# Second layer's node stage: one statistics instruction per tile, scaling on ScalarE, the residual added three tiles at a time

## Chip, cores and metric

One core of one Trainium2 chip. The metric is the device time of the whole kernel in microseconds; lower is better.

## What is computed

A two-layer graph network with a layer norm ahead of each layer, over 12,500 nodes of 128 numbers and 200,000 edges. Cut to what matters:

```python
h = jnp.maximum(_layernorm(x, axis=-1), 0.0)
x = x + tanh(h @ Wn_w + Wn_b + (aggr @ Wg_w + Wg_b))   # layer 0; aggr: sum over edges of gated h
h = jnp.maximum(_layernorm(x, axis=-1), 0.0)           # (x - mean) / sqrt(var + 1e-5), then relu
x = x + node_repr                                      # layer 1: attention over edges, plus h @ loop_weight
```

The stage changed here stands between the layers. It finishes layer 0 for every node (product, tanh, residual), normalises the result into the second `h`, and computes what layer 1 needs of each node: the row of `h`, two scores, and the "basis" `x + h @ loop_weight`.

## The kernel before

The kernel is a row of stages with a barrier between them; each engine has its own list of instructions, and semaphores order the lists. The 12,500 nodes are padded to 98 tiles of 128 rows, and `stage_nodes1` takes them in 14 groups of `G` = 7 tiles, 128 x 896 numbers a group. `k.rows` (`sum_rows` in the trace) stays in SBUF for all 98 tiles. Most buffers (`p_x`, `p_pre`, `p_act_in`, `p_sq`, `p_h`, `p_aT`, `p_basis`) have two slots, and group g uses slot g mod 2. The loops are written with a step for two groups, its first turn unrolled.

The stage has two passes.

**First pass.** SyncE loads `pre` and `x` of group g once `x1s` says that group g - 2 has been added (L1390 to L1392). TensorE transposes the rows and multiplies by `wg`; ScalarE copies the transposes out of PSUM (L1514) and takes the tanh (L1518). VectorE's `prepare` (L1411) adds `pre` to the product. Its `centre` adds `x` (L1415), sums each row (L1417), scales the sum to a negative mean (L1419), and subtracts the mean in place (L1421). ScalarE squares the centred rows (L1525), and VectorE's `spread` (L1429) sums the squares, one group later. VectorE's order is prepare(g), centre(g - 1), spread(g - 2). After the last group come one small scaling (L1434), ScalarE's square root (L1530) and a reciprocal (L1436), each over 128 x 98.

**Second pass.** For each group VectorE's `scale` writes `p_h` in one instruction (L1442). Its `finish` (L1444 to L1456) writes `p_basis` with seven `scalar_tensor_tensor` (L1449), one a tile, and copies the scores with six small ones (L1455). TensorE transposes `p_h` (L1496) and multiplies by 130 columns (L1504). ScalarE issues the stage's stores and copies the transposes: `copy2(g)` waits for `hs`, issues the store of `p_h` (L1534) and copies (L1537); `store(g)` issues the stores of `p_basis` (L1541) and of the scores (L1544). ScalarE's order is copy2(g), store(g - 1). `scale(g)` waits for `h_out`, that is for the landing of the store of group g - 2, which frees its slot; VectorE's order is scale(g + 1), finish(g - 1).

The first layer has its own node statistics at L449 to L463 and its own scaling at L1145; they are the nearest relatives of what the change puts into this stage.

Of the kernel before, what the change touches and what calls it, by code (L numbers as in the profile page):

```python
# [24 lines left out]
P = 128  # L25
# [1306 lines left out]
def stage_nodes1(nc, k, x):  # L1332
# [4 lines left out]
    with ExitStack() as ctx:  # L1337
# [4 lines left out]
        sq = c.sb("p_sq", [P, 2, G, D])  # L1342
# [3 lines left out]
        sums = c.sb("p_sums", [P, 4, TILES])  # L1346
# [4 lines left out]
        turned, copied, mult, prepared, gates, x1s, link, centred, squared, varied = (  # L1351
            c.sem("p_" + s) for s in ("turned", "copied", "mult", "prepared", "gates", "x1s", "link", "centred",
                                      "squared", "varied"))
        noted, rooted, hs, turned2, copied2, looped, basics, taken = (
            c.sem("p_" + s) for s in ("noted", "rooted", "hs", "turned2", "copied2", "looped", "basics", "taken"))
# [13 lines left out]

        def of(n, g):  # L1370
            return sums[:, n, bass.ds(g * G, G)]

        def wide(ap):
            return bc(ap.unsqueeze(2), [P, G, D])
# [31 lines left out]
        def _(dve):  # L1406
# [6 lines left out]
            def centre(g, s, i):  # L1413
                dve.wait_ge(gates, g + 1)
                dve.tensor_tensor(rows_of(g), act_in[:, s], xg[:, s], ALU.add).then_inc(x1s, 1)  # L1415
                dve.wait_ge(x1s, g + 1)
                dve.tensor_reduce(of(0, g), rows_of(g), AX, ALU.add).then_inc(link, 1)  # L1417
                dve.wait_ge(link, 2 * g + 1)
                dve.tensor_scalar(of(1, g), of(0, g), -1.0 / D, None, ALU.mult).then_inc(link, 1)  # L1419
                dve.wait_ge(link, 2 * g + 2)  # L1420
                dve.tensor_tensor(rows_of(g), rows_of(g), wide(of(1, g)), ALU.add).then_inc(centred, 1)  # L1421
                if not (isinstance(g, int) and g == 0):
                    spread(g - 1, 1 - s)

            def spread(g, s):

                dve.wait_ge(squared, g + 1)
                dve.sem_inc(noted, 1)
                dve.tensor_reduce(of(2, g), sq[:, s], AX, ALU.add).then_inc(varied, 1)  # L1429

            in_pairs(dve, prepare, centre)
            spread(GROUPS - 1, 1)
            dve.wait_ge(varied, GROUPS)
# [3 lines left out]
            dve.wait_ge(varied, GROUPS + 2)  # L1437

            def scale(g, s, i):
                wait(dve, turned2, g - 1)  # L1440
                wait(dve, h_out[s], 16 * i)
                dve.scalar_tensor_tensor(h[:, s], rows_of(g), 0.0, wide(of(2, g)), ALU.max, ALU.mult).then_inc(hs, 1)  # L1442

            def finish(g, s, i):  # L1444
                dve.wait_ge(looped, g + 1)
                wait(dve, b_out[s], 16 * i)
                for t in range(G):
                    part = psL[:, t // 3, (t % 3) * (D + 2):(t % 3 + 1) * (D + 2)]
                    dve.scalar_tensor_tensor(basis[:, s, t], part[:, 0:D], sums[:, 1, bass.ds(g * G + t, 1)],  # L1449
                                             k.rows[:, bass.ds(g * G + t, 1), :].squeeze(1),  # L1450
                                             ALU.subtract, ALU.add).then_inc(basics, 1)
                for a, n in ((0, 3), (3, 3), (6, 1)):
                    part = psL[:, a // 3, 0:n * (D + 2)].rearrange("p (t d) -> p t d", t=n)
                    for m in range(2):
                        mv = dve.tensor_copy(k.node_scores[:, m, bass.ds(g * G + a, n)], part[:, :, D + m])  # L1455
                mv.then_inc(taken, 1)  # L1456

            def step(i):
                for s in range(2):
                    g = 2 * i + s  # L1460
                    if not (isinstance(g, int) and g == GROUPS - 1):
                        scale(g + 1, 1 - s, i + s)
                    if not (isinstance(g, int) and g == 0):
                        finish(g - 1, 1 - s, i if s else i - 1)
            scale(0, 0, 0)
            repeat(dve, PAIRS - 1, step)
            step(PAIRS - 1)
            finish(GROUPS - 1, 1, PAIRS - 1)

# [40 lines left out]
        def _(act):  # L1510
# [5 lines left out]
            def gate(g, s, i):  # L1516
                act.wait_ge(prepared, g + 1)
                act.activation(act_in[:, s], act_in[:, s], ACT.Tanh).then_inc(gates, 1)  # L1518
                if not (isinstance(g, int) and g == 0):
                    square(g - 1, 1 - s)  # L1520

            def square(g, s):
                act.wait_ge(centred, g + 1)
                wait(act, varied, g)
# [3 lines left out]
            square(GROUPS - 1, 1)  # L1528
            act.wait_ge(varied, GROUPS + 1)
            act.activation(sums[:, 3], sums[:, 0], ACT.Sqrt).then_inc(rooted, 1)  # L1530

            def copy2(g, s, i):
                act.wait_ge(hs, g + 1)
# [5 lines left out]
            def store(g, s, i):  # L1539
                act.wait_ge(basics, G * g + G)  # L1540
# [6 lines left out]
            in_pairs(act, copy2, store)  # L1547
# [508 lines left out]
```

## Time and profile before

| | |
|---|---|
| Median of 3 runs | 5182.68 us (5175.19 to 5184.73) |
| The profiled execution | 5207.29 us; its span is 5205.7 us |
| PE busy | 3672.9 us, 71% of the span |
| POOL busy | 3522.0 us, 68% |
| DVE busy | 3334.5 us, 64% |
| ACT busy | 2664.3 us, 51% |

Times in the trace count from the span's start. "Busy" is the time in which an engine had an instruction at work. ACTq and SPq rows are DMA issues of ScalarE's and SyncE's lists. In a timeline the columns are start, duration, engine, line, operation, output and input, count, and in brackets the idle time before it and what ended it; a row with a count above one is a run of such instructions merged.

### The profile page before, as it was taken

Reading aid. Unit: us, or ns where it says so; the run is one execution under the profiler, and the core shown is the slowest. Engines: PE = TensorE matmul, PEld = TensorE weight load, DVE = VectorE, ACT = ScalarE, POOL = GpSimd, SP = SyncE. Lnnn points to the kernel's source line nnn. Section 1 sums busy time; section 2 is a strip of 40 time slices with the busy share of each in tenths; the row PEclk is TensorE's granted clock in tenths of the full one; section 3 lists DMA queues with packets and bytes.
Section 4 is the critical chain, followed back from the end, with each engine's and each line's share of the span. In section 5 each row is a group of like instructions: output and inputs, shape, how many; then the busy total and the mean of one; then the engine's idle time right before and its main releaser. Section 6 shows DMA issues by size and latency. Waiting matters only on the chain. (4 is left out here: it accounts for less than half of the span.)

```text
span 5205.7 us, 114388 instructions
## 1 busy us (share of the span) xinstructions
PE 3672.9 (71%) x23652; PEld 2753.4 (53%) x23757; DVE 3334.5 (64%) x10133; ACT 2664.3 (51%) x6780; POOL 3522.0 (68%) x3736
## 2 busy tenths in 40 slices
PE   1386667788778878886765477777777777777774
PEld 1265555666666666665664344444444444444442
DVE  6276557888787878887346555555555555555555
ACT  0141113444444434443762277777777777777774
POOL 2177777777777777777860477777777777777770
PEclk8598888999999999999996655555555555555555
DMA  4786437876787656665654533333333333333334
GB/s 117 143 195 150 101 95 178 209 190 168 186 207 199 173 161 171 168 167 149 183 162 112 113 78 77 78 81 75 76 75 76 75 76 79 75 75 76 75 77 108
DMA packets 581960, 654.34 MB, mean 126 GB/s; under 512 B 95392, under 2 KB 513047, under 8 KB 581621
## 3 DMA queue, kind: packets, MB, share of 16 engines
q1 hardware_dynamic: 395183, 391.56, 30.8%
q0 software_dynamic: 109344, 227.28, 17.2%
q10 hardware_dynamic: 77094, 32.50, 2.6%
q14 instruction: 311, 2.55, 0.2%
q8 instruction: 28, 0.46, 0.0%
HBM read 459.58 MB, written 191.43 MB: 125 GB/s over the span
## 5 line engine op out<-in xcount | busy, mean ns | idle before, releaser
L1210 POOL DMA_INDIRECT message_rows<-m_rows,m_place x1664 | 1686.7, 1014 | 565.6 <-issue 467.8
L1646 POOL DMA_INDIRECT g_rows<-h_rows,g_place x1664 | 1595.2, 959 | 584.7 <-issue 407.2
L1815 PE MATMUL g_ps<-g_rows,g_member 128*128 128x129 f32 x3328 | 1200.7, 495 | 427.6 <-ACT g_member L1885 231.0
L1815 PEld LDWEIGHTS g_ps<-g_rows,g_member 128*128 128x128 f32 x3328 | 833.1, 311 | 719.3 <-issue 333.1
L1119 ACT COPY m_rows<-m_ps_rows 128x512 f32<-128x512 f32 x416 | 243.5, 585 | 1367.8 <-DMA message_rows<-m_rows,m_place 962.9
L1885 ACT ACTIVATE g_member<-g_away,g_weight,g_minus 128x128 f32<-128x128 f32 x1664 | 820.0, 493 | 60.4
L1747 DVE SCALAR_TENSOR_TENSOR acc<-acc,g_shrink,g_ps 128x129 f32 x1664 | 577.9, 347 | 362.6 <-DVE acc L1747 196.2
L1056 PE MATMUL m_ps_sum<-m_back,m_match 128*128 128x128 f32 x4992 | 664.0, 283 | 110.9 <-DVE sum_rows L939 51.8
L1056 PEld LDWEIGHTS m_ps_sum<-m_back,m_match 128*128 128x128 f32 x4992 | 595.7, 193 | 138.3 <-DVE sum_rows L939 75.3
L1880 ACT ACTIVATE g_away<-iota,dst_cols 128x128 f32<-128x128 f32 x1664 | 644.4, 387 | 0.0
L1040 PE MATMUL m_ps_rows<-node_rows,m_member 128*128 x3328 | 517.5, 303 | 148.9 <-issue 136.0
L939 DVE TENSOR_TENSOR sum_rows<-sum_rows,m_ps_sum 128x128 f32 x1248 | 357.7, 287 | 337.6 <-PE m_ps_sum L1056 120.6
L1707 DVE TENSOR_REDUCE g_top<-g_ps_v 128x4 f32<-128x512 f32 x416 | 287.8, 692 | 440.8 <-PE g_ps_v L1795 407.6
L1040 PEld LDWEIGHTS m_ps_rows<-node_rows,m_member 128*128 128x128 f32 x3328 | 438.6, 206 | 201.0 <-issue 200.5
L1127 ACT ACTIVATE m_match<-iota,m_back 128x128 f32<-128x128 f32 x1248 | 409.6, 393 | 71.0 <-PE m_ps_sum L1056 68.1
L1025 PE MATMUL m_ps_both<-base,ident 128*128 128x392 f32 x832 | 412.3, 580 | 0.0
L1020 PE MATMUL m_ps_count<-m_hot,allb 128*128 128x98 bf16 x1664 | 149.1, 214 | 300.2 <-DVE m_hot L899 265.2
L1795 PE MATMUL g_ps_v<-g_table,g_pick 48*128 48x128 bf16 x1664 | 252.0, 305 | 100.4 <-ACT g_table L1856 77.7
L909 DVE TENSOR_TENSOR m_chosen<-m_hot,m_ps_both 128x456 f32<-128x456 bf16 x416 | 260.6, 627 | 40.3 <-PE m_ps_both L1030 38.9
L1020 PEld LDWEIGHTS m_ps_count<-m_hot,allb 128*128 128x128 bf16 x1664 | 93.6, 101 | 357.3 <-issue 244.8
L1795 PEld LDWEIGHTS g_ps_v<-g_table,g_pick 48*128 48x128 bf16 x1664 | 141.9, 127 | 240.8 <-issue 240.8
L895 DVE TENSOR_SCALAR m_member<-m_wide,iota_p 128x512 f32<-128x512 bf16 x416 | 207.4, 499 | 89.7 <-DMA m_high<-item_high 67.8
(283 smaller groups left out, 4753.3 us busy)
## 6 DMA issues: line engine op xcount, KB each, us to landing
m_back<-message_rows SPq DMA_DIRECT2D x416, 387.0 KB
m_wide<-item_dst SPq DMA_DIRECT2D x416, 128.0 KB
g_wide<-item_dst SPq DMA_DIRECT2D x104, 512.0 KB
message_rows<-zero SPq DMA_DIRECT2D x350, 129.0 KB, 8.2
m_high<-item_high SPq DMA_DIRECT2D x416, 87.0 KB
message_rows<-m_rows,m_place POOLq DMA_INDIRECT x1664
g_rows<-h_rows,g_place POOLq DMA_INDIRECT x1664
p_pre<-pre_rows SPq DMA_DIRECT2D x14, 448.0 KB, 3.9
```

Source lines behind the costliest of these rows:

```text
L939: dve.tensor_tensor(mine, mine, total[:, s, q], ALU.add).then_inc(added, 1)
L1025: pe.matmul(rank, k.ident[:], bc(k.base[:, s].unsqueeze(1), [P, W, TILES]), start=True, stop=False)
L1040: mm = pe.matmul(ps_rows[:, s, t, :], member[:, s, t, :], k.u[:, bass.ds(tiles[t], 1), :].squeeze(1), start=True, stop=True)
L1056: mm = pe.matmul(total[:, r % 2, q], match[:, r % 2, 2 * q + j], chunks[:, r, 2 * q + j, 0:D], start=(j == 0), stop=(j == 1))
L1127: op = act.activation(match[:, r % 2, n], k.iota[:], ACT.Abs, scale=-1.0, bias=chunks[:, r, n, D:D + 1])
L1210: pool.indirect_dma_start(k.table_d[:], bass.IndirectOffsetOnAxis(place[:, r, t:t + 1], 0), rows[:, r, t, :], None).then_inc(landed[r], 16)
L1646: pool.indirect_dma_start(rows[:, r, j, 1:D + 2], None, k.h1_d[:], bass.IndirectOffsetOnAxis(place[:, r, j:j + 1], 0)).then_inc(row_in[r], 16)
L1747: dve.scalar_tensor_tensor(acc, acc, shrink[:, r % 2, j:j + 1], ps[:, j % BANKS, 0:D + 1], ALU.mult, ALU.add).then_inc(added, 1)
L1795: mm = pe.matmul(ps_v[:, q % 2, t * P:(t + 1) * P], pick[:, QUAD * q + t], table[:, s], start=False, stop=(t == QUAD - 1))
L1815: pe.matmul(ps[:, j % BANKS, 0:D + 1], member[:, j % SLOTS], rows[:, r, j, 0:D + 1], start=True, stop=True).then_inc(summed, 1)
L1880: act.activation(away[:, j % 2], k.iota[:], ACT.Abs, scale=-1.0, bias=k.dst_col[:, bass.ds(it, 1)]).then_inc(distances, 1)
L1885: act.activation(member[:, j % SLOTS], away[:, j % 2], ACT.Relu, scale=minus[:, s, j:j + 1], bias=weight[:, s, j:j + 1]).then_inc(members, 1)
```

## The change

In the first pass, `centre` keeps L1415 and replaces the row sum, the mean and the subtraction by seven `bn_stats`, one a tile, which give each row's moments in six numbers. ScalarE's square and VectorE's `spread` go. `k.rows` stays uncentred. After the last group, six small VectorE instructions over 128 x 98 turn the moments into variance plus epsilon; ScalarE takes the root; two more VectorE instructions give a rate and an offset for each row.

In the second pass, `scale` moves from VectorE to ScalarE: seven `activation` (Relu with the row's rate and offset) a group. It stands at the head of `copy2(g)`, as scale(g + 1), ahead of the store of group g. `finish` adds the residual with three `tensor_tensor`, over 3, 3 and 1 tiles. ScalarE's order after `scale` is as before: copy2(g), store(g - 1).

```diff
-                dve.tensor_reduce(of(0, g), rows_of(g), AX, ALU.add).then_inc(link, 1)
-                dve.wait_ge(link, 2 * g + 1)
-                dve.tensor_scalar(of(1, g), of(0, g), -1.0 / D, None, ALU.mult).then_inc(link, 1)
-                dve.wait_ge(link, 2 * g + 2)
-                dve.tensor_tensor(rows_of(g), rows_of(g), wide(of(1, g)), ALU.add).then_inc(centred, 1)
-                if not (isinstance(g, int) and g == 0):
-                    spread(g - 1, 1 - s)
+                for t in range(G):
+                    at = bass.ds(g * G + t, 1)
+                    st = dve.bn_stats(moments[:, at, :].squeeze(1), k.rows[:, at, :].squeeze(1))
+                st.then_inc(rated, 1)
...
-            dve.tensor_scalar(sums[:, 0], sums[:, 2], 1.0 / D, EPS, ALU.mult, ALU.add).then_inc(varied, 1)
+            dve.wait_ge(rated, GROUPS)
+            dve.tensor_tensor(spreads[:, 0], moments[:, :, 1], moments[:, :, 4], ALU.add).then_inc(varied, 1)
+            dve.tensor_tensor(spreads[:, 1], moments[:, :, 1], moments[:, :, 4], ALU.subtract).then_inc(varied, 1)
+            dve.wait_ge(varied, 2)
+            dve.tensor_tensor(spreads[:, 2], spreads[:, 1], spreads[:, 1], ALU.mult).then_inc(varied, 1)
+            dve.wait_ge(varied, 3)
+            dve.tensor_tensor(spreads[:, 1], moments[:, :, 2], moments[:, :, 5], ALU.add).then_inc(varied, 1)
+            dve.wait_ge(varied, 4)
+            dve.scalar_tensor_tensor(spreads[:, 2], spreads[:, 2], D / 4.0, spreads[:, 1], ALU.mult, ALU.add).then_inc(varied, 1)
+            dve.wait_ge(varied, 5)
+            dve.tensor_scalar(spreads[:, 1], spreads[:, 2], 1.0 / D, EPS, ALU.mult, ALU.add).then_inc(varied, 1)
             dve.wait_ge(rooted, 1)
-            dve.reciprocal(sums[:, 2], sums[:, 3]).then_inc(varied, 1)
+            dve.reciprocal(rate[:, 0], spreads[:, 3]).then_inc(centred, 1)
+            dve.wait_ge(centred, 1)
+            dve.scalar_tensor_tensor(rate[:, 1], spreads[:, 0], -0.5, rate[:, 0], ALU.mult, ALU.mult).then_inc(centred, 1)
...
-                for t in range(G):
-                    part = psL[:, t // 3, (t % 3) * (D + 2):(t % 3 + 1) * (D + 2)]
-                    dve.scalar_tensor_tensor(basis[:, s, t], part[:, 0:D], sums[:, 1, bass.ds(g * G + t, 1)],
-                                             k.rows[:, bass.ds(g * G + t, 1), :].squeeze(1),
-                                             ALU.subtract, ALU.add).then_inc(basics, 1)
                 for a, n in ((0, 3), (3, 3), (6, 1)):
                     part = psL[:, a // 3, 0:n * (D + 2)].rearrange("p (t d) -> p t d", t=n)
+                    dve.tensor_tensor(basis[:, s, a:a + n], part[:, :, 0:D], k.rows[:, bass.ds(g * G + a, n), :],
+                                      ALU.add).then_inc(basics, 1)
...
-                act.activation(sq[:, s], rows_of(g), ACT.Square).then_inc(squared, 1)
...
+            act.wait_ge(centred, 2)
+
+            def scale(g, s, i):
+                wait(act, turned2, g - 1)
+                wait(act, h_out[s], 16 * i)
+                for t in range(G):
+                    at = bass.ds(g * G + t, 1)
+                    op = act.activation(h[:, s, t], k.rows[:, at, :].squeeze(1), ACT.Relu, scale=rate[:, 0, at], bias=rate[:, 1, at])
+                op.then_inc(hs, 1)
 
             def copy2(g, s, i):
+                if not (isinstance(g, int) and g == GROUPS - 1):
+                    scale(g + 1, 1 - s, i + s)
                 act.wait_ge(hs, g + 1)
                 act.dma_start(group(hv, g)[:, :, 0:D], h[:, s]).then_inc(h_out[s], 16)
                 act.wait_ge(turned2, g + 1)
```

## Rows read from the trace of the kernel before

**Rows 1.** Busy time in four windows: first pass, join, second pass, attention

```profile
core 0: us, PE busy (x) PEld busy (x) DVE busy (x) ACT busy (x) POOL busy (x), PEclk, DMA share, GB/s
2707.70:2819.00 111.30, 58.11 (x294) 54.44 (x294) 71.74 (x79) 36.92 (x41) 0.00 (x0) 0.67 0.42 116
2819.00:2826.10 7.10, 0.00 (x0) 0.00 (x0) 5.42 (x8) 2.58 (x4) 0.00 (x0) 0.50 0.00 1
2826.10:2912.30 86.20, 51.89 (x294) 46.17 (x294) 47.00 (x196) 12.67 (x14) 0.00 (x0) 0.80 0.73 150
2912.30:5195.00 2282.70, 1624.69 (x7081) 1062.05 (x7185) 1310.32 (x4207) 1619.67 (x4060) 1595.40 (x1665) 0.50 0.32 78
```

**Rows 2.** What VectorE waited for, first pass (us in total, times, longest)

```profile
DVE p_act_in L1411 <- DMA p_x<-in_x: 26.6, 12, 3.4
```

**Rows 3.** The timeline of one group of the first pass, DVE and SPq

```profile
2749.10 1.09 DVE L1411 TENSOR_TENSOR p_act_in<-p_psG,p_pre 128x896 f32<-128x896 f32 x1 [2.10 <-DMA p_x<-in_x]
2750.10 1.08 DVE L1415 TENSOR_TENSOR sum_rows<-p_act_in,p_x 128x896 f32 x1
...
2751.82 0.51 SPq L1392 DMA_DIRECT2D p_x<-in_x  x1
...
2756.92 1.09 DVE L1411 TENSOR_TENSOR p_act_in<-p_psG,p_pre 128x896 f32<-128x896 f32 x1 [2.06 <-DMA p_x<-in_x]
```

**Rows 4.** What VectorE waited for, second pass

```profile
DVE p_h L1442 <- DMA h_rows<-p_h: 23.9, 11, 4.4
```

**Rows 5.** The timeline of the second pass: first store, a steady group, the end

```profile
2827.25 0.39 ACTq L1534 DMA_DIRECT2D h_rows<-p_h  x1
...
2832.60 1.09 DVE L1442 SCALAR_TENSOR_TENSOR p_h<-sum_rows,p_sums 128x896 f32<-128x896 f32 x1 [4.38 <-DMA h_rows<-p_h]
...
2853.35 0.38 ACTq L1541 DMA_DIRECT2D basis_rows<-p_basis  x1
...
2854.57 0.94 ACTq L1534 DMA_DIRECT2D h_rows<-p_h  x1
2855.61 0.91 ACT L1537 COPY p_aT<-p_psT 128x896 f32<-128x896 f32 x1 [4.82 <-PE p_psG L1504]
...
2861.53 1.09 DVE L1442 SCALAR_TENSOR_TENSOR p_h<-sum_rows,p_sums 128x896 f32 x1 [2.43 <-DMA h_rows<-p_h]
...
2895.09 1.09 DVE L1442 SCALAR_TENSOR_TENSOR p_h<-sum_rows,p_sums 128x896 f32<-128x896 f32 x1 [2.64 <-DMA h_rows<-p_h]
...
2900.37 1.90 DVE L1449 SCALAR_TENSOR_TENSOR p_basis<-p_psG,p_sums,sum_rows 128x128 f32<-128x128 f32 x7 [1.99 <-PE p_psG L1504]
```

**Rows 6.** The timeline of VectorE at the end of the first pass

```profile
2814.48 1.09 DVE L1417 TENSOR_REDUCE p_sums<-sum_rows  x1
...
2817.93 1.08 DVE L1415 TENSOR_TENSOR sum_rows<-p_act_in,p_x 128x896 f32<-128x896 f32 x1
2819.05 1.09 DVE L1417 TENSOR_REDUCE p_sums<-sum_rows 128x7 f32<-128x896 f32 x1
...
2826.13 1.09 DVE L1442 SCALAR_TENSOR_TENSOR p_h<-sum_rows,p_sums 128x896 f32<-128x896 f32 x1
```

**Rows 7.** The timeline of the first layer's last group of statistics, and after

```profile
73.17 1.45 DVE L449 BATCH_NORM_STATS2 sum_rows<-sum_rows 128x6 f32<-128x128 f32 x7 [1.69 <-DMA sum_rows<-in_x]
...
77.58 0.26 DVE L463 SCALAR_TENSOR_TENSOR sum_rows<-e_spreads,sum_rows 128x98 f32<-128x98 f32 x1
```

**Rows 8.** The timeline of one group of the first layer's scaling on ScalarE

```profile
277.17 1.65 ACT L1145 ACTIVATE sum_rows<-sum_rows 128x128 f32<-128x128 f32 x4
```

**Rows 9.** One instruction's duration in ns (min/median/max): such an activation; PSUM added to SBUF

```profile
L1145 ACT ACTIVATE sum_rows<-sum_rows x98: 477/480/493, 177.9 to 367.1; 128x128 f32<-128x128 f32 x98
...
L947 DVE TENSOR_TENSOR sum_rows<-m_ps_sum,sum_rows x25: 410/680/693, 186.0 to 380.8; 128x512 f32<-128x512 f32 x24, 128x256 f32<-128x256 f32 x1
```

**Rows 10.** Stores of the second pass by line (KB each, median us to landing)

```profile
h_rows<-p_h ACTq DMA_DIRECT2D x14, 448.0 KB, 6.2
basis_rows<-p_basis ACTq DMA_DIRECT2D x14, 448.0 KB, 3.1
```

More of the change, by code:

```diff
@@ L1341, in stage_nodes1 @@
         act_in = c.sb("p_act_in", [P, 2, G, D])
-        sq = c.sb("p_sq", [P, 2, G, D])
+        moments = c.sb("p_moments", [P, TILES, 6])
         h = c.sb("p_h", [P, 2, G, D])
@@ L1345, in stage_nodes1 @@
         basis = c.sb("p_basis", [P, 2, G, D])
-        sums = c.sb("p_sums", [P, 4, TILES])
+        spreads = c.sb("p_spreads", [P, 4, TILES])
+        rate = c.sb("p_rate", [P, 2, TILES])
         psT = c.ps("p_psT", [P, 8, P])
@@ L1350, in stage_nodes1 @@
         x_in = [c.sem("p_x_in0"), c.sem("p_x_in1")]
[L1351 to L1355, printed above, removed]
+        turned, copied, mult, prepared, gates, x1s, rated, varied, rooted, centred = (
+            c.sem("p_" + s) for s in ("turned", "copied", "mult", "prepared", "gates", "x1s", "rated", "varied", "rooted",
+                                      "centred"))
+        hs, turned2, copied2, looped, basics, taken = (
+            c.sem("p_" + s) for s in ("hs", "turned2", "copied2", "looped", "basics", "taken"))
         h_out = [c.sem("p_h_out0"), c.sem("p_h_out1")]
@@ L1368, in rows_of @@
             return k.rows[:, bass.ds(g * G, G), :]
[L1370 to L1374, printed above, removed]
         def in_pairs(eng, one, other):
@@ L1425, in spread @@
[L1425 to L1429, printed above, removed]
-            in_pairs(dve, prepare, centre)
-            spread(GROUPS - 1, 1)
-            dve.wait_ge(varied, GROUPS)
-            dve.tensor_scalar(sums[:, 0], sums[:, 2], 1.0 / D, EPS, ALU.mult, ALU.add).then_inc(varied, 1)
-            dve.wait_ge(rooted, 1)
-            dve.reciprocal(sums[:, 2], sums[:, 3]).then_inc(varied, 1)
@@ L1437, in _ @@
[L1437 to L1442, printed above, removed]
+                for t in range(G):
+                    at = bass.ds(g * G + t, 1)
+                    st = dve.bn_stats(moments[:, at, :].squeeze(1), k.rows[:, at, :].squeeze(1))
+                st.then_inc(rated, 1)
@@ L1459, in step @@
                 for s in range(2):
[L1460 to L1468, printed above, removed]
+                    finish(2 * i + s, s, i)
+            repeat(dve, PAIRS, step)
         @block.tensor
@@ L1518, in gate @@
                 act.activation(act_in[:, s], act_in[:, s], ACT.Tanh).then_inc(gates, 1)
[L1519 to L1524, printed above, removed]
-                act.activation(sq[:, s], rows_of(g), ACT.Square).then_inc(squared, 1)
-            in_pairs(act, copy, gate)
-            square(GROUPS - 1, 1)
-            act.wait_ge(varied, GROUPS + 1)
-            act.activation(sums[:, 3], sums[:, 0], ACT.Sqrt).then_inc(rooted, 1)
+            in_pairs(act, copy, gate)
+            act.wait_ge(varied, 6)
+            act.activation(spreads[:, 3], spreads[:, 1], ACT.Sqrt).then_inc(rooted, 1)
+            act.wait_ge(centred, 2)
[6 more added lines that the diff above has]
+                op.then_inc(hs, 1)
             def copy2(g, s, i):
+                if not (isinstance(g, int) and g == GROUPS - 1):
+                    scale(g + 1, 1 - s, i + s)
                 act.wait_ge(hs, g + 1)
@@ L1539, in store @@
             def store(g, s, i):
-                act.wait_ge(basics, G * g + G)
+                act.wait_ge(basics, 3 * g + 3)
                 act.dma_start(group(bv, g), basis[:, s]).then_inc(b_out[s], 16)
@@ L1545, in store, with both @@
                                   ).then_inc(score_out, 16)
-            in_pairs(act, copy2, store)
+            def both(i):
+                copy2(2 * i, 0, i)
+                if not (isinstance(i, int) and i == 0):
+                    store(2 * i - 1, 1, i - 1)
+                copy2(2 * i + 1, 1, i)
+                store(2 * i, 0, i)
+            scale(0, 0, 0)
+            repeat(act, PAIRS - 1, both)
+            both(PAIRS - 1)
+            store(GROUPS - 1, 1, PAIRS - 1)
             for s in range(2):
```

## Prediction

> **What bounds the kernel now.** I read the page's share of busy time first, and it does not help: it averages stages with different limits, and the diff touches one stage. So the next view is the windows. The stage has a first pass of 111.3 us, a join of 7.1 us with TensorE and the DMA engines idle, and a second pass of 86.2 us, together 204.6 us of 5205.7 [rows 1]. No engine is full in either pass: VectorE is busy 71.74 of 111.30 us and 47.00 of 86.20 us, ScalarE 12.67 of 86.20 us. Something other than throughput sets the period, and the waits say what.
>
> In the first pass VectorE waits 12 times, 26.6 us in all, for the load of `p_x` [rows 2]. One period is a ring: L1415 adds a group, SyncE may then load the group two further on into the freed slot, the load lands, L1411 and L1415 run. In the timeline L1415 starts at 2750.10 and ends near 2751.2, SyncE issues the load of `x` at 2751.82, and L1411 starts at 2756.92, 5.1 us after that issue and after 2.06 us idle [rows 3]. The period is 2756.92 - 2749.10 = 7.8 us. Row sums, means, subtraction and `spread` run inside the 5.7 us between the end of L1415 and the next L1411.
>
> In the second pass the wait is for a store: L1442 waits 11 times, 23.9 us in all, for the store of `p_h` from the same slot to land [rows 4]. The store of 2854.57 releases the L1442 of 2861.53, 6.96 us from its issue [rows 5]. But each slot is used every second group, so two such latencies overlap. From the first L1442 at 2826.13 [rows 6] to the last at 2895.09 [rows 5] are 13 periods of 5.3 us.
>
> **First pass, statistics.** Removed a group: L1417 (1.09), L1419, L1421 and L1429, on VectorE from 2814.48 to the next L1415 at 2817.93, 3.45 us [rows 6]; and a square on ScalarE. Added: seven `bn_stats`. The first layer's seven take 1.45 us together [rows 7]. VectorE saves 2.0 us a group, and in twelve of fourteen groups it saves nothing, since the ring of [rows 3] contains L1411 and L1415 but not these; the idle time grows from 2.1 to about 4.1 us. If that cover were gone, the price would be 12 x 2.0 = 24 us of gain; I find no reason for it, since the loads are the same and are issued at the same event.
>
> The last group has no further load to wait for. There the 2.0 us count: the last L1415 moves from 2817.93 to 2815.93, and its statistics start at 2817.05 instead of 2819.05.
>
> **The join.** Before, from 2819.05 to the first scaling at 2826.13 are 7.08 us [rows 6]. Afterwards the chain is the first layer's, instruction for instruction: statistics at 73.17, last small instruction 77.58 + 0.26 = 77.84, that is 4.67 us with the root inside [rows 7]. I add 0.08 for the hand-over to ScalarE. The first scaling starts at 2817.05 + 4.75 = 2821.8, 4.3 us earlier.
>
> **Second pass, the scaling.** On ScalarE four such activations take 1.65 us and start 0.39 apart [rows 8], and one lasts 0.48 [rows 9]; seven take 6 x 0.39 + 0.48 = 2.8 us. In place of one VectorE instruction of 1.09 us [rows 5] that is a longer instruction sequence on an engine with room: ScalarE would have 0.91 + 2.8 = 3.7 us of work a group plus three DMA issues, of which I count the first 0.94 and the others 0.38 us each [rows 5], 5.4 us, about the old period. If throughput were all, the move would cost next to nothing.
>
> The order is what costs. ScalarE now runs scale(g + 1), then the issue of the store of group g, then the copy, then store(g - 1), then scale(g + 2). But scale(g + 2) waits for the landing of the store of group g, and the store of g + 1 stands behind scale(g + 2) in ScalarE's list, though `p_h` of g + 1 has been ready for a whole period. So the two stores, which overlap now, follow one another: issue, landing, seven activations, next issue. The period is L + R + I, with L from a store's issue to the scaling that it releases, R the seven activations, I from their end to the next issue. The copy (0.91 us) and the other two issues fit inside L; TensorE and VectorE fit in the period.
>
> - **L.** The first store, with nothing ahead of it on the queue, took 2832.60 - 2827.25 = 5.35 us; a steady one took 6.96 us, with the basis store issued 1.2 us ahead [rows 5]. After the change nothing stands close ahead: basis and scores of g - 1 go out behind the store of g. That speaks for the low end; the looped issue is longer, 0.94 against 0.39 us [rows 5], so I take 5.35 + 0.35 = 5.7. Bounds 5.35 and 6.96.
> - **R.** 2.8 us; if the seven do not overlap at all, 7 x 0.48 = 3.4.
> - **I.** The trace has no such hand-over inside ScalarE. From VectorE's end (2826.13 + 1.09) to ScalarE's issue at 2827.25 is 0.03 us, a looped issue has register work before it; I take 0.25, bounds 0.1 and 0.45.
>
> Period 8.75 us, bounds 8.25 and 10.8. The first two scalings wait for nothing and take 5.5 us, to 2827.3; twelve periods follow, and the last scaling ends at 2827.3 + 12 x 8.75 = 2932.3. Before, it ended at 2895.09 + 1.09 = 2896.2. That is 36.1 us later.
>
> The Trainium skill, page "DMA: Bandwidth & Descriptors", section "Anatomy of one DMA — SWDGE (gpsimd) path", fits a DMA as a fixed 2.0 us plus bytes over 436 GB/s. For 448 KB that is an estimate of 3.05 us, with which the period would be 6.1 us and the kernel about 4 us slower; the measured 5.35 us of the first store speaks against it. Its section "Queues, rings and completion order" says that a completion increment lands only after every earlier write of that DMA engine, which is the direction that I take for L: with the score store behind, no longer ahead.
>
> **Second pass, the residual.** Seven instructions of 1.90 us [rows 5] become three. An add from PSUM takes 0.41 us over 128x256 (the least of its row) and 0.68 over 128x512 [rows 9]; on the line through both 128x384 takes 0.55 and 128x128 0.28, the three 1.4 us, and some 1.2 with the overlap that the seven show. Saved 0.7 us a group, hidden, as VectorE is then idle for most of the period. It shows only in the last two groups, where product, finish, product, finish follow one another: -1.3 us. Against that, the last copy stands behind the seven activations and a store's issue, about +0.9 us. The tail from the last scaling to the next stage, 16.1 us before (2896.2 to 2912.3), is then 15.7.
>
> **The sum.** -4.3 (join, with the last group) enters the 36.1 already; with the tail -0.4 the stage ends 35.7 us later, near 2948. The attention stage behind it is the same code. The sum is made against the profiled 5207.3 us, which is 24.6 us above the median of the runs; the terms are latencies of one stage, so I carry them over as they are: 5182.7 + 35.5 = 5218 us, 0.7% slower.
>
> **Rivals.**
>
> - *The stores stay heavy (0.13).* L stays between the median landing of 6.2 us [rows 10] and 6.96, because the basis and score stores behind it share the DMA engines; with R up to 3.4 the period is 9.3 to 10.8. At 10.2 the sum is 12 x 1.45 = 17 us more, 5235 us. For it: the median of the 14 stores is above the first one's 5.35 us, and the first is the least disturbed. Against: the steady ones had 448 KB issued just ahead.
> - *The serial order costs little (0.04).* It decides if L falls to what a basis store takes, 3.1 us [rows 10]: period 6.05, last scaling end 2827.3 + 72.6 = 2899.9, +3.7, tail -0.4: 5186 us, no change that can be told. For it: same bytes and same queue, and the page's fit. Against: the 5.35 us, with nothing ahead.
> - *Faster (0.03).* The attention stage takes 2282.7 us with the granted clock at 0.50, the lower level of 1.2 GHz, after 0.80 in the second pass [rows 1]. If the longer second pass left TensorE so that the clock came back to the 2.4 GHz level in attention, TensorE's 1625 us there would shrink, and a shortening of 2% of the stage (46 us) turns the sign. Against: the clock was 0.50 across the join and stayed 0.50 through the stage with TensorE busy for 71% of it; a second pass with TensorE less busy is no reason for a higher clock.
>
> **How the numbers follow.** A change within 0.2% (10.4 us) is about what a measurement of this kernel cannot tell from none. The serial period near 8.75 us has 0.80. Its own bounds, 8.25 to 9.3, give 5212 to 5225; heavy stores reach 5235 to 5243, and the runs scatter by some 5 us around their median. I give 5205 to 5238. Faster 0.03, same 0.04, slower 0.93.
>
> **What the profile would show.** Right: L1411 still waits for the load of `p_x` every 7.8 us; the join takes 4.7 us; in the second pass the seven activations wait for DMA `h_rows<-p_h` twelve times, and the stores of `p_h` are 8.7 us apart instead of 5.3; the DMA share there falls from 0.73 to about 0.5. Wrong: if those stores are under 6 us apart, the landing is short; if ScalarE waits for TensorE's or VectorE's semaphores, another ring binds; if attention is not 2282.7 us, something outside the stage moved.

## The result, and the profile after

The changed kernel takes 5194.74 us, median of 20 runs (5187.97 to 5202.06), against 5182.27 (5175.19 to 5187.38) for the kernel before: ratio 1.0026, 95% interval 1.0020 to 1.0032. It is slower by 12.5 us. The forecast was slower by 35.5 us, range 5205 to 5238: the direction holds, the size and the range do not.

The profiled executions must be compared by stage. The stage begins at 2691.1 in the trace after and at 2707.7 in the trace before, 16.6 us apart over code that is the same, so the spans (5195.6 and 5205.7) say nothing of the change. The windows of the changed kernel's trace, cut at its own joints (first pass with the join, second pass, attention):

```profile
core 0: us, PE busy (x) PEld busy (x) DVE busy (x) ACT busy (x) POOL busy (x), PEclk, DMA share, GB/s
2691.10:2806.80 115.70, 55.05 (x294) 51.77 (x294) 54.97 (x134) 26.22 (x31) 0.00 (x0) 0.68 0.40 111
2806.80:2899.10 92.30, 50.88 (x294) 47.63 (x294) 22.68 (x126) 50.22 (x112) 0.00 (x0) 0.74 0.58 140
2899.10:5140.10 2241.00, 1623.02 (x7081) 1058.34 (x7185) 1289.09 (x4181) 1617.40 (x4060) 1593.58 (x1665) 0.50 0.29 75
```

| us, from trace | first pass and join | second pass | stage | attention |
|---|---|---|---|---|
| before | 118.4 | 86.2 | 204.6 | 2236.3 |
| changed | 115.7 | 92.3 | 208.0 | 2241.0 |
| difference | -2.7 | +6.1 | +3.4 | +4.7 |

The attention stage is counted here from its first load to the first load of the output stage, 5148.6 in the trace before. The second pass is 6.1 us longer, not 40; and a stage whose code was not touched is 4.7 us longer.

The first pass, the timeline of VectorE in the changed kernel:

```profile
2741.85 1.09 DVE L1406 TENSOR_TENSOR p_act_in<-p_psG,p_pre 128x896 f32<-128x896 f32 x1 [3.87 <-PE p_psG L1463]
2742.86 1.08 DVE L1410 TENSOR_TENSOR sum_rows<-p_act_in,p_x 128x896 f32 x1
2744.09 1.68 DVE L1414 BATCH_NORM_STATS2 p_moments<-sum_rows  x7
2749.52 1.09 DVE L1406 TENSOR_TENSOR p_act_in<-p_psG,p_pre 128x896 f32<-128x896 f32 x1 [3.75 <-DMA p_x<-in_x]
```

L1406 is the old L1411. Its period is 7.67 us, its idle time 3.8 us where it was 2.1 [rows 3]. The join is as forecast: the last statistics start at 2802.07 and the first scaling at 2806.77, 4.70 us where 4.75 was said.

Two turns of this loop are longer than before, though. The fourth L1406 starts 9.42 us behind the third:

```profile
2709.03 1.09 DVE L1406 TENSOR_TENSOR p_act_in<-p_psG,p_pre 128x896 f32<-128x896 f32 x1 [4.34 <-DMA p_x<-in_x]
...
2718.45 1.09 DVE L1406 TENSOR_TENSOR p_act_in<-p_psG,p_pre 128x896 f32<-128x896 f32 x1 [5.46 <-DMA p_x<-in_x]
```

The tenth starts 8.83 us behind the ninth. This is no accident of one execution. All nine traces (here and below) with the new statistics and two load slots have both, with 8.9 to 9.6 and 8.6 to 9.1 us; the five with the old statistics and two slots have 7.9 to 8.2 and 7.8 to 7.9 us. The `x` of the fourth is loaded at the same point of the stage as before (issue 20.7 us after its start) and releases L1406 6.7 us later, where it was 5.2; why, no run shows.

The second pass, the timeline of ScalarE in the changed kernel (the row of the score store is L1527, the one of `p_basis` L1524):

```profile
2827.12 1.65 ACT L1510 ACTIVATE p_h<-sum_rows,p_rate 128x128 f32 x4 [2.86 <-DMA h_rows<-p_h]
2828.63 0.38 ACTq L1517 DMA_DIRECT2D h_rows<-p_h  x1
2828.67 1.25 ACT L1510 ACTIVATE p_h<-sum_rows,p_rate 128x128 f32 x3
2829.82 0.88 ACT L1520 COPY p_aT<-p_psT 128x896 f32<-128x896 f32 x1
2830.26 0.38 ACTq L1524 DMA_DIRECT2D basis_rows<-p_basis  x1
2830.84 0.48 ACTq L1527 DMA_DIRECT2D h_rows<-node_scores  x1
2833.05 1.65 ACT L1510 ACTIVATE p_h<-sum_rows,p_rate 128x128 f32 x4 [2.34 <-DMA h_rows<-p_h]
2834.56 0.38 ACTq L1517 DMA_DIRECT2D h_rows<-p_h  x1
```

The ring that was forecast is there: activations, store, landing, next activations. But the store goes out at 2828.63, 1.51 us after the first of the seven activations has started and with three of them still to start; and the next group starts 4.42 us after that issue. The period is 1.5 + 4.4 = 5.9 us. ScalarE waits for the landing in ten groups, and the landings are shorter than in [rows 10]:

```profile
ACT p_h L1510 <- DMA h_rows<-p_h: 21.4, 10, 2.9
```

```profile
h_rows<-p_h ACTq DMA_DIRECT2D x14, 448.0 KB, 4.1
basis_rows<-p_basis ACTq DMA_DIRECT2D x14, 448.0 KB, 3.5
```

(First fence: the wait of the second pass for that landing, total, times and longest; second: its DMA issues, KB and median us to landing.)

### The profile page after: what moved, and what is told of

Its sections match the earlier page's. It is cut to its first block and busy times, and to the rows that moved or that the text cites. A ratio compares the mean times of both kernels' runs of the same rounds, so it can differ in the third digit from the quotient of the medians.

```text
span 5195.6 us, 114519 instructions
## 1 busy us (share of the span) xinstructions
PE 3667.9 (71%) x23652; PEld 2746.9 (53%) x23757; DVE 3297.1 (63%) x10111; ACT 2686.4 (52%) x6864; POOL 3523.0 (68%) x3736
## 5 line engine op out<-in xcount | busy, mean ns | idle before, releaser
L1130 ACT ACTIVATE m_match<-m_match,ones 128x384 f32<-128x384 f32 x416 | 255.9, 615 | 13.6
```

## The experiments

Kernels that were measured together shared a chip and the runs of the kernel before; the chips differ between groups. Ratios are to that kernel. pad_act, pad14, scores_last and finish7 were run once each, so only their traces are used. Stages are cut as in the table above.

### Both kernels again, on one chip

**again_before**, no edit.

> The kernel before once more, unchanged, so that both kernels have a trace and times from one chip. Theory A (the cost is in the node stage): its stage, 204.6 us in the first trace (2707.7 to 2912.3), is again 204 to 206 us. Rival B (the rest of the kernel differs between executions or kernels by more than the stage does): the stages in front, which ended at 2707.7 in the first trace, end elsewhere by 10 us or more, with the same code.

Ratio 1.0004 (0.9995 to 1.0013). The stage begins at 2715.9 and takes 203.6 us, attention 2237.3 us.

**again_after**, no edit.

> The changed kernel once more, unchanged, beside the kernel before on one chip. The first traces give its node stage 208.0 us (2691.1 to 2899.1) against 204.6, which is 3.4 us, and the medians say 12.5 us. Theory A: on one chip the stage accounts for all of the difference, about 12 us. Rival B: the stage again accounts for 3 to 5 us, and the rest lies in stages whose code is the same.

Ratio 1.0022 (1.0013 to 1.0031), 12 us. First pass and join 116.2, second pass 94.1, stage 210.3 us: 6.7 us more than before. Attention 2241.4 us: 4.1 us more. Together 10.8 of the 12 us. So neither text was quite right: the stage accounts for about half, and attention for most of the rest. Rival B holds for the beginning of the kernel: with the same code the stage began at 2707.7, 2715.9, 2691.1 and 2713.9 in the four traces.

### The size of the ring

**wait_all**: the store of group g waits for the end of the activations of group g + 1.

```diff
                     scale(g + 1, 1 - s, i + s)
-                act.wait_ge(hs, g + 1)
+                    act.wait_ge(hs, g + 2)
+                else:
+                    act.wait_ge(hs, g + 1)
                 act.dma_start(group(hv, g)[:, :, 0:D], h[:, s]).then_inc(h_out[s], 16)
```

> The changed kernel, with the store of group g issued only when the activations of group g + 1 have ended. Theory A (ScalarE's list runs ahead of its engine: the store is issued while activations are still queued, 1.5 us after their start, so only 1.5 us of the ring is activations): this takes that away, the period goes from 5.7 to 4.2 + 2.85 + 0.2 = 7.25 us, the kernel 12 x 1.5 = 18 us slower than the changed one. Rival C (the period is bound by something else, the landing or the DMA engines): no change.

5239.12 against 5219.51 us for again_after on the same chip, 19.6 us more (18 expected); ratio 1.0066 (1.0052 to 1.0079). The second pass is 111.9 us, 17.8 more. Its timeline on ScalarE:

```profile
2853.04 2.80 ACT L1510 ACTIVATE p_h<-sum_rows,p_rate 128x128 f32 x7 [3.31 <-DMA h_rows<-p_h]
2856.00 0.38 ACTq L1519 DMA_DIRECT2D h_rows<-p_h  x1
...
2860.71 2.80 ACT L1510 ACTIVATE p_h<-sum_rows,p_rate 128x128 f32 x7 [3.33 <-DMA h_rows<-p_h]
```

This is the ring that the prediction described: 2.80 us of activations (R), 0.16 us to the issue (I), then the landing. In the changed kernel the issue does not wait for the activations ahead of it in the list, since all it needs is `p_h` of the group before; ScalarE's list runs ahead of its engine. The Trainium skill, page "Advanced Engine Details and Errata", section "Engine Queue Depths", gives ScalarE a queue of 8 instructions; the trace agrees that activations queue up ahead of the engine, with one running and three still to start when the store is issued; how deep the queue is, no run here shows.

**store_first**: the store of group g ahead of the activations of g + 1.

```diff
-                if not (isinstance(g, int) and g == GROUPS - 1):
-                    scale(g + 1, 1 - s, i + s)
                 act.wait_ge(hs, g + 1)
                 act.dma_start(group(hv, g)[:, :, 0:D], h[:, s]).then_inc(h_out[s], 16)
+                if not (isinstance(g, int) and g == GROUPS - 1):
+                    scale(g + 1, 1 - s, i + s)
```

> The changed kernel with one exchange in ScalarE's order: the store of group g is issued ahead of the activations of group g + 1. Theory A (the store behind the activations makes a ring of landing and 1.5 us of activations, 5.7 us): the ring spans two groups, the period falls to what ScalarE's work and half of the longer ring allow, about 5.0 us, 12 x 0.7 = 8 us faster than the changed kernel. Rival C (the DMA engines or the landing set 5.7 us): within 3 us of the changed kernel.

5221.0 us, ratio 1.0024 (1.0015 to 1.0034): no gain, and the second pass is 98.0 us, 3.9 longer than in again_after. A miss for theory A. The issues in its timeline:

```profile
2849.20 0.38 ACTq L1524 DMA_DIRECT2D basis_rows<-p_basis  x1
...
2849.78 0.41 ACTq L1527 DMA_DIRECT2D h_rows<-node_scores  x1
2850.66 0.69 ACTq L1515 DMA_DIRECT2D h_rows<-p_h  x1
...
2857.06 2.80 ACT L1510 ACTIVATE p_h<-sum_rows,p_rate 128x128 f32 x7 [1.77 <-DMA h_rows<-p_h]
```

The store now goes out right behind the basis and score stores, as in the kernel before, and lands in 6.2 us (median) instead of 4.4. Two groups take 12.1 to 13.0 us in the steady part, against 11.8 to 12.9 in again_after. The waits of its activations in the second pass:

```profile
ACT p_h L1510 <- issue: 24.7, 6, 5.0
ACT p_h L1510 <- DMA h_rows<-p_h: 8.3, 6, 1.8
```

So the landing is the smaller part. In every second group the list first has to get past the basis and score stores, whose issues wait for VectorE's `finish` of the group before (2861.36 and 2861.94, behind L1439 and L1442 at 2859.70 to 2861.32), then past the store of `p_h`; the activations start at 2863.86 after 3.2 us of idle time. Moving the store ahead took the wait for the landing mostly away and put a wait for VectorE in its place.

**scores_last**: the kernel before, with one store of all scores after the loop in place of the 14.

```diff
-                    act.dma_start(group(hv, g)[:, :, D:D + 1], k.node_scores[:, 0, bass.ds(g * G, G)].unsqueeze(2)
-                                  ).then_inc(score_out, 16)
...
             in_pairs(act, copy2, store)
+                act.dma_start(k.h1_d.rearrange("(t p) d -> p t d", p=P)[:, :, D:D + 1], k.node_scores[:, 0, :].unsqueeze(2)
+                              ).then_inc(score_out, 16)
```

> The kernel before with the 14 stores of the scores (4 bytes a row) replaced by one after the last group. It asks why a store of p_h takes 6.0 to 6.2 us to land before and 4.1 to 4.4 after the change. Theory E (it waits for the writes of the basis and score stores issued just ahead of it; the scores' writes are the slow part): the median falls to 5 us or less. Rival H (the 448 KB of the basis store ahead are what it queues behind): it stays at 5.8 or more.

The median landing of the `p_h` stores is 5.3 us, between the two marks. The scores' stores account for 0.7 to 0.9 of the difference of 1.6 to 2.1 us. The rest is not shown: it may go with the basis store ahead, or with the `p_h` store of the group before, which is still on its way when the next one is issued. (The one store of the scores takes 21.6 us to land behind the last group, so this is no gain.)

The traces bear on why the first store misled me. It is the same store in every kernel, with nothing ahead of it; what differs is how soon the next `p_h` store follows. 1.8 us behind it: 5.3 and 5.1 us (both traces of before), 5.1 (scores_last), 5.0 (before_three_loads), 4.8 (pad_act, pad14). 2.1 us (dve_scale and three_loads, below): 4.5 and 4.4. 2.7 us (three_h): 4.3. 3.6 us (store_first): 4.6. 4.6 us and 4.7 (both traces after): 4.3 and 4.4. 7.1 us (wait_all): 4.1. Only with a follower within 2 us does it come above 4.7; the 5.35 us of [rows 5] (landing and hand-over) were not undisturbed. No run moves that follower alone, so this is read off a row of kernels, not shown by an experiment.

**three_h**: the changed kernel with three slots for `p_h`, the second pass written out on TensorE and ScalarE.

```diff
-        h = c.sb("p_h", [P, 2, G, D])
+        h = c.sb("p_h", [P, 3, G, D])
...
-                wait(act, h_out[s], 16 * i)
+                wait(act, h_out[g % 3], 16 * (g // 3))
```

> The changed kernel with three slots for p_h instead of two, the second pass of TensorE and ScalarE written out instead of looped. Scale(g + 1) then waits for the store of g - 2, which landed long before. Theory A (the landing stands in the ring of the second pass): period from 5.9 us to 4.7 to 5.0 (ScalarE's 3.7 us of work and its issues, or the DMA engines' 4.6 us), the second pass from 94 to 80 to 84 us. Rival J (the DMA engines or the chain through TensorE and VectorE set it): above 90 us.

Ratio 0.9998 (0.9988 to 1.0007). The second pass is 84.0 us, as expected of theory A, though the landings are now longer, 6.5 us (median) and up to 7.9. ScalarE's activations wait no more for a landing; 17.0 of their 20.8 us of waiting are for VectorE's scores:

```profile
ACT p_h L1514 <- DVE node_scores L1442: 17.0, 5, 3.7
```

### The parts of the change

**dve_scale**: the changed kernel with the scaling back on VectorE, in two instructions, both orders as before.

```diff
+                dve.tensor_tensor(h[:, s], rows_of(g), wide(1, g), ALU.add).then_inc(less, 1)
+                dve.wait_ge(less, g + 1)
+                dve.scalar_tensor_tensor(h[:, s], h[:, s], 0.0, wide(0, g), ALU.max, ALU.mult).then_inc(hs, 1)
```

> The changed kernel with the scaling back on VectorE, in two instructions over 7 tiles (add the negative mean, then maximum and product), VectorE's and ScalarE's orders of the second pass as in the kernel before. Theory A (the second pass pays for the scaling standing ahead of the store in ScalarE's list): the second pass, 94.1 us in the changed kernel and 85.9 before, comes back to 86 to 88 us, and the stage ends 6 to 8 us sooner than in the changed kernel. Rival F (the seven or three instructions of the residual, or the uncentred rows, cost the time): it stays near 94.

Ratio 0.9982 (0.9973 to 0.9991). The second pass is 87.2 us, the stage 203.6, 6.7 less than in again_after: the scaling in ScalarE's list is what the second pass pays for. This run moves engine and order together; store_first, with the order alone, gained nothing, so it is not only the order. The kernel is 7.7 us faster than before with an equal stage; its attention stage takes 2229.9 us.

**finish7**: the changed kernel with seven additions of the residual a group.

```diff
+                for t in range(G):
+                    part = psL[:, t // 3, (t % 3) * (D + 2):(t % 3 + 1) * (D + 2)]
+                    dve.tensor_tensor(basis[:, s, t], part[:, 0:D], k.rows[:, bass.ds(g * G + t, 1), :].squeeze(1),
+                                      ALU.add).then_inc(basics, 1)
```

> The changed kernel with the residual added by seven instructions a group instead of three. Prediction of record: this part is hidden except in the last two groups, worth 0.6 us in each. So the second pass grows by 1 to 2 us over the changed kernel's 92.3 to 94.1. Rival K (VectorE's finish stands in the ring): it grows by 8 us or more.

The second pass is 94.7 us, 0.6 to 2.4 more than in the changed kernel, which agrees with the forecast (hidden but for the end) and excludes rival K. Its attention stage takes 2250.3 us, which the next group takes up.

### The attention stage, whose code is the same

**pad_dve** and **pad24**: the changed kernel with 50, and with 24, memsets of one column on VectorE at the start of the stage, where it is idle for 11 us.

```diff
+            for n in range(50):
+                dve.memset(pad[:, n:n + 1], 0.0)
             in_pairs(dve, prepare, centre)
```

> The changed kernel with 50 memsets of one column each on VectorE at the start of the stage, where it is idle for 11 us. They put VectorE's loop of the attention stage at the same place in its list, instruction 2106, as in the kernel before (2056 in the changed one). The attention stage takes 2236.3 and 2237.3 us in the two traces of before and 2241.0 to 2242.3 us in the four of changed kernels, with the same code. Theory D (the place of VectorE's loop in its list sets 4.5 us): 2237 us here, and the kernel 4 to 5 us faster than the changed one. Rival G (the place of ScalarE's loop, 945 before and 1018 after, sets it, or what the stage leaves behind): 2241 to 2242 us.

> The changed kernel with 24 memsets of one column on VectorE at the start of the stage, where it is idle. VectorE's loop of the attention stage starts at instruction 2080 of its list, as in finish7, ScalarE's at 1018 in both. Theory D (the place of VectorE's loop in its list sets the attention stage's time): 2250 us, as in finish7, and the kernel 9 us slower than the changed one, though only 1.5 us of idle engine time was used. Rival N (finish7's 2250 us came from its seven additions, or by chance): 2241 us.

The first and the last load that bound the attention stage (first start, then last start of the row; the second row's first start is the end), in pad_dve:

```profile
L1625 SPq DMA_DIRECT2D g_tile_i<-item_tiles x1: 345/345/345, 2923.6 to 2923.6; - x1
...
L1924 SPq DMA_DIRECT2D o_basis<-basis_rows x14: 367/368/557, 5151.9 to 5198.5; - x14
```

and in pad24:

```profile
L1625 SPq DMA_DIRECT2D g_tile_i<-item_tiles x1: 344/344/344, 2914.3 to 2914.3; - x1
...
L1924 SPq DMA_DIRECT2D o_basis<-basis_rows x14: 367/368/558, 5163.9 to 5210.4; - x14
```

That is 2228.3 us and 2249.6 us, against 2241.0 and 2241.4 without padding. The kernels follow: 0.9995 (0.9986 to 1.0005) and 1.0043 (1.0027 to 1.0058), against 1.0022 for again_after. The padding itself, in the timelines of pad24 and pad_dve:

```profile
2705.61 0.71 DVE L1419 MEMSET p_pad<- 128x1 f32 x24 [4.17 <-PEq L695]
2713.62 1.44 DVE L1419 MEMSET p_pad<- 128x1 f32 x50 [4.18 <-PEq L695]
```

So 0.7 us of work on an idle engine (half of what I had said) makes the kernel 11 us slower, and 1.4 us of it makes it 14 us faster, by ratios from different chips. Rival N falls: pad24 has the changed kernel's three additions and shares with finish7 the places of both loops.

**pad_act** and **pad14**: the kernel before with 73 copies of one column on ScalarE, and with 14 memsets on VectorE, at the same point.

> The kernel before with 73 copies of one column on ScalarE at the start of the stage, which put ScalarE's loop of the attention stage at instruction 1018, as in the changed kernel; VectorE's stays at 2106. Theory D (VectorE's place): the attention stage stays at 2237 us. Rival G (ScalarE's place): 2241 to 2242 us.

> The kernel before with 14 memsets of one column on VectorE at the start of the stage; VectorE's loop of the attention stage then starts at instruction 2120 of its list, which is 2056 + 64. Attention stages so far by the places of VectorE's and ScalarE's loops: 2106 and 945, 2237 us; 2106 and 1018, 2228; 2106 and 940, 2228; 2100 and 935, 2230; 2056 and 1018 to 1020, 2241 to 2242. Theory D (each list's place has a price of its own, VectorE's at 2056 about 13 us over 2106, ScalarE's at 945 about 9 us over the others), with a step of 64 instructions: 2250 us. Without that step: any other value between 2228 and 2250. Rival L (places have nothing to do with it, the chips differ): the same as the kernel before on this chip.

pad_act: attention 2228.6 us. pad14: 2228.6 us. Both are 8 to 9 us under the 2236.3 and 2237.3 us of the kernel before, one by ScalarE's list alone and one by VectorE's alone. So the sum that theory D made of two separate prices, and its step of 64, are wrong (2250 was expected of pad14). The 73 copies are not free: they take 6.87 us on ScalarE, and first pass and join of pad_act take 122.8 us instead of 117.7 and 118.4.

Rival L, that the chips differ, needs a word, because all four traces of one chip (dve_scale, pad_dve, pad_act, scores_last) have 2228.3 to 2229.9 us, and the kernel before has no trace there. Its runs there say that its attention stage was longer: dve_scale has the same stage and is 7.7 us faster (medians of 11 and 21 runs). On another chip finish7, three_h, three_loads and pad14 have 2250.3, 2241.3, 2229.3 and 2228.6 us. So the chip is not the cause. But the single executions of pad_act and pad14 (5216.28 and 5202.48 us, against medians of 5213.78 and 5204.04 for the kernel before) do not show the gain in the whole kernel. Nor is it TensorE's clock: the granted clock in this stage is 0.50, the 1.2 GHz level, in the traces of 2220.9 us as in those of 2250.3.

All places measured (an instruction's place is my count in the engine's list; the traces confirm the length of VectorE's loop, 470 instructions a turn):

| VectorE's loop at | ScalarE's loop at | attention, us |
|---|---|---|
| 2056 | 1018 to 1020 (both traces after, wait_all, store_first) | 2241.0, 2241.4, 2241.1, 2242.3 |
| 2056 | 1079 (three_h) | 2241.3 |
| 2080 | 1018 (finish7, pad24) | 2250.3, 2249.6 |
| 2100 | 935 (dve_scale) | 2229.9 |
| 2106 | 945 (both traces before) | 2236.3, 2237.3 |
| 2106 | 1018, 940 (pad_dve, pad_act, scores_last) | 2228.3, 2228.6, 2228.3 |
| 2120 | 945 (pad14) | 2228.6 |
| 2121 | 1079 (both_three, below) | 2220.9 |
| 2165 | 935 (three_loads, below) | 2229.3 |
| 2167 | 945 (before_three_loads, below) | 2233.4 |

Part of the difference shows in VectorE's waits between 3200 and 5000, in the changed kernel (again_after; total, times, longest):

```profile
DVE g_mine L1681 <- issue: 82.5, 22, 4.0
DVE acc L1739 <- issue: 29.7, 22, 1.4
```

and in pad_dve:

```profile
DVE g_mine L1684 <- issue: 69.3, 22, 3.5
...
DVE acc L1742 <- issue: 13.5, 10, 1.4
```

`g_mine` is the first tile written behind the loop's branch: 22 turns, 22 waits of 3 to 4 us for nothing that the profile shows. These waits do not explain the longest stages: in finish7 and pad24 they are 66.5 and 62.2 us for `g_mine` and 9.5 and 6.8 us for `acc`, no more than in pad_dve, which is 21 us shorter. The Trainium skill, page "Runtime: NRT & Kernel Launch", section "Instruction fetch mechanics", says that instructions are fetched in blocks of 256 and that a branch to a block outside the window stalls until it is fetched; the trace agrees as far as a wait at every turn goes. By which rule the place makes 2228 or 2250 us of it stays open: by my count VectorE's loop of 470 instructions lies inside two such blocks at 2056 and 2080, where the stage took longest, and reaches into a third at 2100 and above. ScalarE's place counts too.

### Versions that beat both

**three_loads**: dve_scale with three slots for the loads of the first pass, written out.

```diff
-                wait(sp, x1s, g - 1)
-                sp.dma_start(pre[:, s], group(prev, g)).then_inc(x_in[s], 16)
-                sp.dma_start(xg[:, s], group(xv, g)).then_inc(x_in[s], 16)
+                wait(sp, x1s, g - 2)
+                sp.dma_start(pre[:, g % 3], group(prev, g)).then_inc(x_in[g % 3], 16)
+                sp.dma_start(xg[:, g % 3], group(xv, g)).then_inc(x_in[g % 3], 16)
```

> The kernel with the scaling on VectorE (two instructions) and, in the first pass, three slots instead of two for the loads of pre and x, the first pass written out instead of looped. Theory A (in the first pass the ring of load, L1406 and L1410 sets 7.8 us a group, and the statistics are hidden in it): two loads overlap, the period falls to what the DMA engines and VectorE need, 4 to 5 us, and the first pass to 75 to 85 us from 116, the kernel 30 to 40 us faster than before. Rival I (the loads are bound by the DMA engines' rate, so overlapping them gives little): the first pass stays above 105 us.

Ratio 0.9902 (0.9886 to 0.9919), 50 us, more than the 30 to 40 expected. First pass and join take 67.3 us, below the 75 to 85 expected; the second pass takes 89.8 us here, 2.6 more than in dve_scale, for which I have no reason. The period of VectorE in the first pass is 3.9 us here:

```profile
2746.69 1.09 DVE L1402 TENSOR_TENSOR p_act_in<-p_psG,p_pre 128x896 f32<-128x896 f32 x1
...
2748.81 1.45 DVE L1410 BATCH_NORM_STATS2 p_moments<-sum_rows 128x6 f32<-128x128 f32 x7
...
2750.58 1.09 DVE L1402 TENSOR_TENSOR p_act_in<-p_psG,p_pre 128x896 f32<-128x896 f32 x1 [0.31 <-DMA p_x<-in_x]
```

**before_three_loads**: the same three slots in the kernel before, with its old statistics.

> The kernel before with three slots for the loads of the first pass, written out, its statistics in five instructions as they were. Theory A (the ring of loads hides the statistics; without it VectorE sets the period, 5.7 us a group with the old statistics, 3.6 with the new): first pass to first scaling 92 to 98 us, against 67.3 in three_loads and 118 before. Rival M (the statistics cost nothing even without the ring, since the loads' rate sets the period): 67 to 75 us.

Ratio 0.9949 (0.9936 to 0.9963), first pass and join 94.3 us. Now the statistics set the period:

```profile
2751.21 1.09 DVE L1406 TENSOR_TENSOR p_act_in<-p_psG,p_pre 128x896 f32<-128x896 f32 x1 [1.37 <-issue]
...
2755.67 1.08 DVE L1424 TENSOR_REDUCE p_sums<-p_sq 128x7 f32<-128x896 f32 x1
2756.66 1.08 DVE L1406 TENSOR_TENSOR p_act_in<-p_psG,p_pre 128x896 f32<-128x896 f32 x1
```

5.45 us here. With the loads out of the way, the new statistics with their shorter join are worth 27 us of the 94.3; behind them they were worth 1.5 to 2.7.

**both_three**: the changed kernel with three slots for the loads and three for `p_h`.

> The changed kernel with three slots for the loads and three for p_h, the first and second pass written out. Theory A: first pass 67 us, second pass 84 us, the stage 151 us against 204 before; the kernel 53 us faster than before if the attention stage takes 2237 us, 10 us more or less by where its loops come to lie (VectorE's at instruction 2121, ScalarE's at 1079).

Ratio 0.9858 (0.9842 to 0.9873), 74 us faster. First pass 67.1, second pass 82.5, stage 149.6 us as expected; attention 2220.9 us, the best of all kernels, with VectorE's loop at 2121 and ScalarE's at 1079.

## Why the prediction was wrong

- **First pass hidden behind the loads: right.** Period 7.67 against 7.8 us, idle time up by 1.7 where 2.0 was said. three_loads and before_three_loads show the cover and what it hid.
- **Join: right; the last group: wrong.** The join took 4.70 us against 4.75. But from the stage's start to the first scaling the gain was 2.7 us in the first traces and 1.5 in the second, where 4.3 was said. The 2.0 us of the last group did not arrive, because with the new statistics two loads land later, by about 1.5 and 1.0 us; the premise "the loads are the same and are issued at the same event" held for the issue and not for the landing.
- **Serial order of the store and the scaling: right as a mechanism.** Landing waits in ten groups, and three_h removes 10 us by removing them. dve_scale puts the loss on this part.
- **L, 5.7 us: the size was wrong.** It measured 4.4 us (4.7 in wait_all). I took the first store for undisturbed, though another of 448 KB followed 1.8 us behind it; the bound 5.35 was no lower bound. The 0.35 us that I added for a looped issue were nothing: the issue takes 0.38 us in the changed kernel's loop. "Nothing stands close ahead" was the right direction, and store_first and scores_last agree with it, but I used it only to choose an end of a range that was too high as a whole.
- **R + I, 2.8 + 0.25 us: wrong as a mechanism.** The step that failed is "the store of g + 1 stands behind scale(g + 2) in ScalarE's list". It stands behind it in the list, not behind its end: 1.5 us after its start. wait_all enforces what I had assumed and costs 19.6 us; there R is 2.80 and I 0.16 us, as forecast, and the period 7.67. The trace of before shows the same in the first layer, where I had not looked: ScalarE's list issues a load while the copy ahead of it still runs. Its timeline there:

```profile
276.04 0.58 ACT L1119 COPY m_rows<-m_ps_rows 128x512 f32<-128x512 f32 x1 [2.80 <-PE m_ps_rows L1040]
276.48 0.39 ACTq L1136 DMA_DIRECT2D sum_rows<-in_x  x1
```

- Period 8.75 against 5.9 us: 12 x 2.85 = 34 us too many. That is the whole error of the second pass (36.1, the join's 4.3 and the tail's -0.4 make +40.0 forecast; +6.1 measured), shared about equally by L (1.3 us a period) and R + I (1.55 us).
- **The residual: right**, hidden (finish7). The tail took 17.1 and 15.8 us in the two traces, against 15.7.
- **Attention unchanged: wrong.** It is 4.1 to 4.7 us longer with the same code. The padded kernels show that the place of its loops in the engines' lists moves it by that much and more; the rule stays open. No part of the prediction had it; without it the kernel would be 3 to 7 us slower, within what I called no change. That the direction "slower" held is so partly luck.
- The rival "the serial order costs little" had 0.04 and came nearest. Its mechanism was half right: the landing was short, though 4.4 and not 3.1 us, and the overtaking issue was not in it. That its period of 6.05 us (its own terms, 3.1 + 2.8 + 0.25, give 6.15) lies near the measured 5.9 is luck: two errors of 1.3 and 1.55 us cancel.

## What to carry to other kernels

When a DMA issue stands behind compute instructions in one engine's list, ask what it waits for, not what stands ahead of it: without a wait for their results it overtakes those still queued. The landing of the same 448 KB took 4.1 us (median) in the changed kernel and 6.5 in three_h, with other issues around it, so a ring that changes this order changes its own latency; take the bound from the least disturbed case only after looking at what follows it, too. And in this kernel some dozens of instructions ahead of a long loop moved its stage by 10 us either way: before a 0.2% difference is put down to an edit, look at the stages that the edit did not touch.

## What the runs showed that I had not expected

- A store of 448 KB to rows of 516 bytes landed 4.1 us after its issue when nothing else was issued for 7.1 us, and in 6.5 us (median; at most 7.9) in three_h.
- The same attention stage took 2220.9 to 2250.3 us, by the number of instructions ahead of its loops. Traces that share both places agree within 1.3 us, though the median of the kernel before went from 5182 to 5214 us from group to group.
- With the new statistics two of the fourteen turns of the first pass wait 1.0 to 1.5 us longer for their load, in all nine traces that have two load slots. The cause stays open.
